# Two sums of a graph kernel stand together behind every second build step, in place of one behind each

### Which function is being tuned?

```python
h = jnp.maximum(_layernorm(x, axis=-1), 0.0)
# layer 0: sums of h over the edges, weighted with a sigmoid of the edge attributes
ew = jax.nn.sigmoid(jnp.sum(edge_attr, axis=-1, keepdims=True))
scores = jnp.einsum('ehd,ehd->eh', Q[src], K[dst]) * SCALE * ew
sums = jax.ops.segment_sum(V[dst] * scores[..., None], dst, num_segments=n)
cnt = jax.ops.segment_sum(ones, dst, num_segments=n)
# layers 1 and 2: plain and weighted edge sums
agg = jax.ops.segment_sum(x[src], dst, num_segments=n)
agg = jax.ops.segment_sum(x[src] * ew[:, None], dst, num_segments=n)
```

### Which lines change?

The sum behind an even step moves behind the odd step that follows it, ahead of that step's own sum. The pairs stand behind steps 15, 17, ..., 61. The 49th sum is alone: it and the counts stand behind step 63, where they stood behind step 62.

```diff
-assert Y_FIRST + BLOCKS < CHUNK and L0_CHUNK + BLOCKS - 2 == BCHUNKS - 1
+assert Y_FIRST % 2 == 0 and Y_FIRST + BLOCKS < CHUNK and L0_CHUNK + BLOCKS - 2 == BCHUNKS - 1
...
                     if summing and j == Y_FIRST:
                         pe.wait_ge(step_tab_ready, c + 2)
                         pe.sem_inc(chunk_open, 1)
-                    if summing and Y_FIRST <= j < Y_FIRST + NB:
-                        sum_part(c - L0_CHUNK, j - Y_FIRST)
+                    if summing and j > Y_FIRST and j % 2 == 1:
+                        for hi in range(j - Y_FIRST - 1, min(NB, j - Y_FIRST + 1)):
+                            sum_part(c - L0_CHUNK, hi)
```

### What did one profiled run look like?

How to read it: one execution, slowest core, us unless ns; L and a number is a source line. 1 busy time by engine, 2 the same in 40 slices (tenths; PEclk the granted TensorE clock), 3 DMA queues, 4 the chain that set the end, 5 groups by cost and what they waited for, 6 DMA issues and landing times.

```text
span 7273.2 us, 166287 instructions
## 1 busy us (share of the span) xinstructions
PE 5831.9 (80%) x48672; PEld 5019.8 (69%) x48673; DVE 3776.9 (52%) x8806; ACT 2388.1 (33%) x7158; POOL 1703.9 (23%) x1782
## 2 busy tenths in 40 slices
PE   1777779999999999689999999998166666666666
PEld 1666668787878787689999999997144444444444
DVE  7999988888888888421111110102144444444444
ACT  2666665555555555211000000002022222222222
POOL 1000000000000000100000000001777777777771
PEclk9999999999999999889999999998577777777876
DMA  6777778888888888646666666662222222222221
GB/s 193 297 293 296 295 292 326 333 328 329 326 329 325 332 328 330 217 164 269 261 262 266 259 268 261 262 268 96 47 59 61 60 60 60 61 60 60 60 60 30
DMA packets 416841, 1542.50 MB, mean 212 GB/s; under 512 B 73499, under 2 KB 104229, under 8 KB 364796
## 3 DMA queue, kind: packets, MB, share of 16 engines
q1 hardware_dynamic: 357428, 1408.48, 50.8%
q0 software_dynamic: 59008, 129.85, 6.8%
q10 hardware_dynamic: 130, 0.80, 0.0%
HBM read 797.39 MB, written 743.08 MB: 212 GB/s over the span
## 4 chain that ended last, share of the span: by engine, by line
PE 58%; POOL 12%; DVE 11%; issue 10%; ACT 4%; ACTq 3%; DMA 2%; SPq 0%; DVEq 0%; POOLq 0%
PE psum L1232 24%; PE psum L1187 15%; POOL field L871 11%; PE psum L1152 8%; DVE field L1702 4%; PE psum L1461 3%; PE psum L1439 3%; ACT field L993 2%; ACTq L979 1%; ACT field L1100 1%; DVE field L1695 1%; PE psum L1178 1%; DMA field<-head_table,cmp 1%; DVE work L2037 1%; DVE work L2044 1%
## 5 line engine op out<-in xcount | busy, mean ns | idle before, releaser
L1187 PE MATMUL psum<-field 128*128 128x200 bf16 (+1 forms) x14112 | 2061.0, 272 | 48.7 <-DVE field L1702 40.1
L993 ACT COPY field<-psum x4704 | 1667.9, 418 | 1113.8 <-PE psum L1187 1059.3
L1232 PE MATMUL psum<-field 128*128 128x128 f32 x14406 | 1773.3, 284 | 0.0
L1232 PEld LDWEIGHTS psum<-field 128*128 128x128 f32 x14406 | 1757.2, 190 | 0.0
L1702 DVE TENSOR_TENSOR field<-field 128x1176 bf16<-128x1176 bf16 x2352 | 1649.8, 762 | 0.0
L871 POOL DMA_INDIRECT field<-head_table,cmp x1563 | 1501.6, 961 | 476.6 <-issue 471.1
L1187 PEld LDWEIGHTS psum<-field 128*128 128x128 bf16 x14112 | 1053.9, 99 | 329.7 <-issue 50.6
L1178 PE MATMUL psum<-zero_b 128*128 128x2 bf16 x4704 | 794.6, 169 | 261.3 <-ACT field L993 181.4
L1100 ACT COPY field<-psum x1611 | 433.6, 269 | 1041.9 <-PE psum L1461 731.9
L1461 PE MATMUL psum<-field,params 128*128 x3222 | 730.6, 346 | 0.1
L1178 PEld LDWEIGHTS psum<-zero_b 128*128 128x128 bf16 x4704 | 465.6, 99 | 373.1 <-issue 336.3
(11 more groups left out here) (311 smaller groups left out, 3799.5 us busy)
## 6 DMA issues: line engine op xcount, KB each, us to landing
adj<-field SPq DMA_DIRECT2D x1764, 400.0 KB, 4.1
field<-adj SPq DMA_DIRECT2D x294, 1600.0 KB, 9.3
X<-adj SPq DMA_DIRECT2D x49, 1600.0 KB, 7.6
work<-adj SPq DMA_DIRECT2D x49, 1600.0 KB, 7.6
field<-head_table,cmp POOLq DMA_INDIRECT x1563
field<-in_edge_attr SPq DMA_DIRECT2D x4, 3072.0 KB, 20.4
head_table<-field SPq DMA_DIRECT2D x7, 476.0 KB, 3.2
tile_rows<-field SPq DMA_DIRECT2D x1, 3328.0 KB, 14.8
```

The lines of the kernel that those rows point to most:

```text
L993: act.copy(evac[:, :, bass.ds(place, HALF)], build_banks[:, bass.ds(bank, NSEG * SEG)].rearrange("p (w c) -> p w c", w=ARRAYS)).then_inc(p ...
L1187: mm = pe.matmul(build_banks[:, bass.ds(cur[j % ROUND], end - first)], hot, pr[:, first:end], start=False, stop=True, skip_group_check=True)
L1232: mm = pe.matmul(ps_y[slot], source[:, hi, :], adj_in[slot][h].rearrange("p (g c) -> p g c", c=HALF)[:, :, at:at + 2], start=(hi == 0), st ...
```

### What were the times without the change?

| | before |
|---|---|
| median of 3 runs | 7272.17 us (7266.04 to 7272.8) |
| the profiled execution's own time | 7275.16 us |
| its span | 7273.2 us |
| granted TensorE clock, mean | 0.901 |
| TensorE busy | 5831.9 us (80%) |
| VectorE busy | 3776.9 us (52%) |
| ScalarE busy | 2388.1 us (33%) |

### Faster or slower?

New time over old: 1.0153, so slower.

| | before | after |
|---|---|---|
| median | 7268.91 us (7256.9 to 7278.13, 8 runs) | 7379.26 us (7371.09 to 7386.6, 7 runs) |
| ratio | | 1.0153, 95% interval 1.0141 to 1.0164 |
| profiled execution, its span | 7275.16, 7273.2 us | 7371.97, 7370.1 us |
| granted TensorE clock, mean | 0.901 | 0.892 |

The kernel is 110 us slower, where the likeliest case was 10 us faster than the 7272 us measured first. The build with sums is where it went: its 47 chunks start at 1027.1 us in the trace of before and 1026.0 us in that of after, and end at 2935.7 and 3038.0 us, which is 103.4 us longer. (The two traced executions themselves differ by 97 us.)

What follows compares the result with a forecast made beforehand. TensorE was taken to set the pace in the 47 chunks with sums. 7272 us less 26 for the pairs plus 14 for the later counts gave 7260, taken as 7262 us, range 7240 to 7286.

Steps and rivals of the forecast that it cites:

- the likeliest case: Whole kernel: 7262 us against 7272 us; faster by over 0.2% got chance 0.40, within 0.2% got 0.43.
- TensorE sets the pace in the chunks with sums: 47 build chunks with sums: TensorE takes 0.60 us per step with its sum, while VectorE, ScalarE and the transfers wait.
- no matmul is added: 47 build chunks with sums: the change neither adds nor removes a matmul.
- a sum behind a sum is cheaper than one behind a step: 24 pairs in each of 47 chunks: a second sum following a float32 matmul saves 0.023 us, 26 us in all.
- the price of a sum among its own kind: Later layers: 12.22 us a block over 52 matmuls, 0.235 us each, against 0.26 us for a sum in the build.
- The later counts: Chunk's end: counts end one step, 0.34 us, later, moving the next chunk by about 0.3 us, 14 us in all.
- The chain: Chunk turn: counts end, ScalarE copies sums, idles 2.35 us until its next copies; TensorE's fifth step waits 1.16 us.
- the idle time of 2.35 us: Chunk turn: ScalarE's idle time between its copy of the sums and its next copies, 2.35 us.
- VectorE doesn't hold up the fifth step: Next chunk's fifth step: VectorE gets its buffer back earlier, but isn't what holds that step up in the trace.
- The strongest way to the other side: Chunks with sums: changing kinds costs nothing, only later counts remain, 7288 us; slower by over 0.2% got chance 0.17.

### Why was the prediction wrong?

The main cause. The last sum and the four count matmuls of each chunk moved from ahead of step 63, the chunk's last build step, to behind it. ScalarE, which copies the sums out and only then loads the next chunk's bank words into its registers, so began that load 0.6 us after the first of SyncE's six stores was issued, in place of 0.26 to 0.29 us, and with a second store issued in between. The load went from 1.63 to 3.15 us on the mean, TensorE's fifth step of the next chunk waits for the copies behind it, and the granted clock falls to 0.50 after that wait. With nothing but the last sum moved, and no pair at all, the kernel is 1.18% slower (7390.84 against 7303.06 us), with the load at 2.89 us. With the sums where the change put them but the six stores held back until the load is over, the load takes 1.01 us and the loss is gone (7308.13 against 7303.06 us). With the sums where the change put them but that load ahead of the copy of the sums, the load takes 1.02 us and the kernel is 1.03% faster than before (7228.91 us). Of the whole change's 1.53%, the part beyond 1.18% goes with the pairs and the occasion; these two weren't told apart.

Point by point:

- That TensorE sets the pace in the chunks with sums, that no matmul is added, and that a sum behind a sum is cheaper than one behind a step: right. Two steps with two sums went from 1.20 to 1.18 us. The term was forecast at 0.023 us a pair, 26 us in all; steps 16 to 62 gained 0.48 us a chunk, x 47 = 23 us. The forecast took the price of a sum among its own kind as 0.235 us, from 12.22 us a block. The blocks in fact start every 12.43 us, which gives 0.239 us and a saving of 0.021 us a pair, 24 us in all. (It also named 0.025 us as the gap and reckoned with 0.023.) As for its reason, a float32 weight load is longer, 189 ns against 98 ns; that this is what the change of kind costs isn't shown.
- The later counts, forecast at 0.3 us a chunk, 14 us in all: this is the step that failed. The chain was named rightly (counts, ScalarE's copy of the sums, ScalarE's idle time, TensorE's fifth step), and the load does start 0.42 us later against the next chunk's first step, near the 0.3 us. But the idle time of 2.35 us on the chain was carried over as a constant. Most of it is an instruction, the register load, and its length hangs on what SyncE issued ahead of it. Steps 1 to 4 lost 1.92 us a chunk, 90 us in all, of which 1.52 us a chunk is the longer load.
- The clock was not in the sum. The fifth step's wait went from 1.16 to 3.59 us; behind it the granted clock is 0.50, and the step time 0.61 us in place of 0.34. Steps 4 to 16 lost 0.89 us a chunk, 42 us in all, more than the whole gain. The Trainium skill's page "TensorE: Matmul & The Clock Gate", in its Part 1, describes this: after idling the array gets half its pulses, 1.2 in place of 2.4 GHz. By that rule, the trace agrees: the granted clock is 1.00 up to the end of the wait, 0.50 behind it.
- That VectorE doesn't hold up the fifth step: right, TensorE's wait there is put down to ScalarE in both traces.
- The strongest way to the other side, that the pairs save nothing and the later counts cost 16 us, gave 7288 us. The loss was 110 us. No rival asked whether the idle time itself could grow.

With the last sum back behind step 62 and the pairs kept, the kernel took 1.0007 and 1.0011 of the time before, on two chips. So the saving was given back even there, with a register load of 2.21 us against 1.86 us on the same chip. What makes it longer with the pairs isn't known.

### What carries over to other kernels?

Idle time on a chain that the profile puts down to nothing, or to an event long past, is to be opened before it is carried over as a constant: look at the instructions that don't count as busy (register loads, branches, issues) and at what other engines issue at that moment. Here the register load belonged ahead of the stores that another engine issues at the same turn, and ahead of the copy that waits for the sums: 1.02 us there, 3.15 us behind them. Moving the last unit of work of an iteration is another change than moving the ones in the middle, since the next iteration's start hangs on it; price it by itself.

### What did the runs show of the hardware?

- In the chunks with sums, a load of 16 words into an engine's registers takes 1.02 us on ScalarE and 1.11 us on TensorE (medians) when no store was issued shortly ahead. With the first store issued 0.26 to 0.29 us ahead it took 1.6 to 2.3 us on the mean, with 0.6 us and two stores ahead 2.9 to 3.15 us, at most 3.6 us. If it starts 0.2 us ahead of the first store, it is untouched (1.02 us). The rate of the transfers in flight was the same (378 and 373 GB/s).
- The stores need not come right ahead of the load. With the last round's six stores moved behind ScalarE's first load of a chunk, its second one, 2.8 us behind the last store's issue on the mean, took 1.67 in place of 1.02 us, and TensorE's, 2.6 us behind it, took 1.85 in place of 1.11 us. The loads that kept their length in the kernels before and after came 3.6 us or more behind it on the mean.
- The Trainium skill's page "DMA: Bandwidth & Descriptors", section "Latency and other measured facts", states a floor of about 600 ns for such a load. The shortest of these traces' loads of 16 words is 1.0 us.
- A wait of 3.59 us of TensorE was followed by over 6 us at half clock, although it is busy 92% of the 2 us in which the wait begins and all of the 6 us behind it. With that wait at 0.58 us on the mean the clock was at half for 3.4 us in 46 chunks together, with 1.35 us for 81.9 us, with 3.28 us for 259.4 us.
- The same kernel took 7269, 7303 and 7299 us on three occasions (the last two on two different chips), with a load at the turn of 1.63 us in the first and 1.86 us in the last.
